# Two cross attentions on one core: where products that feed or empty one shared PSUM bank stand in the order of work

### What does this kernel compute?

```python
# x0
q = split_heads(x @ Wq + bq); k = split_heads(ctx @ Wk + bk); v = split_heads(ctx @ Wv + bv)
scores = einsum('bhqd,bhkd->bhqk', q, k) / sqrt(16)
scores = where(mask == 0, -1e9, scores)
out = einsum('bhqk,bhkd->bhqd', softmax(scores), v)
x = layernorm(x + out)
# x1: the same without a mask, then
x = layernorm(x + (out @ Wo + bo))
```

### What was edited?

In both layers the products that turn maxima for groups 2 and 3 of a sequence, and for groups 0 and 1 of the next, move from behind a unit of scores (or the maxima product ahead of one) to the middle of it, between its first bank and its second. ScalarE copies each of those rows ahead of the exponential of that unit and no longer behind it. The first two value projections of a sequence move from ahead of `attend` to behind it. The output projection of x1 goes to bank 2 and no longer to bank 7. At the start of x1 the ones are set first in the tile `k3` that the first keys go to, ahead of all other work of VectorE there, and the DMA of a context is issued ahead of those keys. No arithmetic is added or taken away.

```diff
--- before.py
+++ after.py
@@ -299,9 +299,9 @@
                         keys(s0)
                         masks(1)
                 if l in ("x0", "x1"):
+                    contexts(s0 + 2)
                     if l == "x1":
                         keys(s0)
-                    contexts(s0 + 2)
                     queries(0)
                     lower_queries(s0)
                     keys(s0 + 1)
@@ -794,21 +794,21 @@
                     queries(1, 7)
                     context_values(s0 + 2, 0, 4)
                     context_values(s0 + 2, 2, 3)
+                    max_rows(s0, 0)
                     upper_keys(s0 + 2, 0, 6)
-                    max_rows(s0, 0)
+                    max_rows(s0, 1)
                     upper_keys(s0 + 2, 1, 5)
-                    max_rows(s0, 1)
                     block_queries(s0 + 1, 0, 1, 2, 3)
                     for s in range(s0, s0 + B):
                         t = s - s0
                         even = (t - 2) // 2 if t >= 2 and t % 2 == 0 else None
                         odd = (t - 3) // 2 if t >= 3 and t % 2 else None
+                        max_rows(s, 2)
                         exponentials(s, 0)
                         if t:
                             keep_outputs(s - 1)
-                        max_rows(s, 2)
+                        max_rows(s, 3)
                         exponentials(s, 1)
-                        max_rows(s, 3)
                         if t and t + 2 < B:
                             upper_keys(s + 2, 0, 7)
                         exponentials(s, 2)
@@ -816,18 +816,20 @@
                             upper_keys(s + 2, 1, 7)
                         if t + 2 < B:
                             block_queries(s + 2, 0)
-                        exponentials(s, 3)
                         if t + 1 < B:
                             max_rows(s + 1, 0)
+                        exponentials(s, 3)
                         if t + 2 < B:
                             block_queries(s + 2, 1)
-                        exponentials(s, 4)
                         if t + 1 < B:
                             max_rows(s + 1, 1)
+                        exponentials(s, 4)
+                        if t + 2 < B:
+                            block_queries(s + 2, 2)
                         if t and t + 2 < B:
                             context_values(s + 2, 0, 7)
                         if t + 2 < B:
-                            block_queries(s + 2, 2, 3)
+                            block_queries(s + 2, 3)
                         exponentials(s, 5)
                         if t and t + 2 < B:
                             context_values(s + 2, 2, 7)
@@ -1148,13 +1150,14 @@
                 if l in ("x0", "x1"):
                     s0 = B * int(l[1])
                     if l == "x1":
+                        nc.vector.memset(xa["k3"][s0 % 3][:].bitcast(F32), 1.0).then_inc(sem("x_k3set"), 1)
                         dve.wait_ge(sem("x1_oH"), 1)
                         nc.vector.tensor_tensor(xa["oL"][:, 0], PB[:, 4, 0:ST].rearrange("p (t q) -> p t q", t=KH),
                                                 xa["oH"][:, 0].bitcast(F32), ALU.subtract).then_inc(sem("x1_oL"), 1)
                     for n in range(3):
                         nc.vector.memset(xa["q1b"][(s0 + n) % 3][:].bitcast(F32), 0.0).then_inc(sem("x_q1set"), 1)
-                        if l == "x1":
-                            nc.vector.memset(xa["k3"][(s0 + n) % 3][:].bitcast(F32), 1.0).then_inc(sem("x_k3set"), 1)
+                        if l == "x1" and n < 2:
+                            nc.vector.memset(xa["k3"][(s0 + n + 1) % 3][:].bitcast(F32), 1.0).then_inc(sem("x_k3set"), 1)
 
                     def maxima(s, heads):
 
@@ -1191,7 +1194,7 @@
                         nc.vector.tensor_tensor(xa["oL"][:].rearrange("p b t q -> p (b t q)"), PB[:, 3, 0:400],
                                                 xa["oH"][:].rearrange("p b t q -> p (b t q)").bitcast(F32), ALU.subtract).then_inc(sem("x1_oL"), 1)
 
-                    def residual(i, bank=7):
+                    def residual(i, bank=2):
                         dve.wait_ge(sem("x_xb"), B + i + 1)
                         dve.wait_ge(sem("x1_yp"), i + 2)
                         if i:
@@ -1247,7 +1250,7 @@
                     outputs(s0 + B - 1)
                     if l == "x1":
                         split_outputs(PAIRS - 1)
-                        residual(PAIRS - 1, 7)
+                        residual(PAIRS - 1)
                     moments(PAIRS - 1)
                     normalize(l, PAIRS - 1, lambda b: res[:, b])
                     keep_x(l, PAIRS - 1, 5)
@@ -1722,59 +1725,52 @@
                     values(s0 + 2, 1, 4)
                     maxima(s0, 4, 5)
                     values(s0 + 2, 2, 3)
+                    max_rows(s0, 0)
                     maxima(s0, 6, 7)
                     keys(s0 + 2, 0, 6)
                     maxima(s0, 8, 9)
-                    max_rows(s0, 0)
+                    max_rows(s0, 1)
                     keys(s0 + 2, 1, 5)
-                    maxima(s0, 10, 11)
-                    max_rows(s0, 1)
-                    maxima(s0, *range(12, XH))
+                    maxima(s0, *range(10, XH))
                     for s in range(s0, s0 + B):
                         t = s - s0
                         even = (t - 2) // 2 if t >= 2 and t % 2 == 0 else None
 
-                        def unit(n, *heads):
+                        def unit(n, heads, rows=None):
                             maxima(s + 1, *heads[0:1])
                             scores(s, n, 0)
+                            if rows is not None and rows[0] < s0 + B:
+                                max_rows(*rows)
                             maxima(s + 1, *heads[1:2])
                             scores(s, n, 1)
 
-                        unit(0, 0, 1)
+                        unit(0, (0, 1), (s, 2))
                         if t:
                             attend(s - 1, 1)
                         maxima(s + 1, 2)
-                        max_rows(s, 2)
-                        unit(1, 3)
-                        max_rows(s, 3)
+                        unit(1, (3,), (s, 3))
                         if t and t + 2 < B:
                             keys(s + 2, 0, 7)
                         maxima(s + 1, 4)
                         if t:
                             outputs(s - 1)
 
-                        unit(2, 5, 6)
+                        unit(2, (5, 6))
                         maxima(s + 1, 7)
                         if t and t + 2 < B:
                             keys(s + 2, 1, 7)
                         if l == "x1" and t >= 3 and t % 2:
-                            mix_outputs((t - 3) // 2, 7)
-
-                        unit(3, 8, 9)
-                        if t + 1 < B:
-                            max_rows(s + 1, 0)
-
-                        unit(4, 10, 11)
-                        if t + 1 < B:
-                            max_rows(s + 1, 1)
+                            mix_outputs((t - 3) // 2, 2)
+
+                        unit(3, (8, 9), (s + 1, 0))
+                        unit(4, (10, 11), (s + 1, 1))
+                        maxima(s + 1, 12)
+                        attend(s, 0)
                         if t and t + 2 < B:
                             values(s + 2, 0, 7)
-                        maxima(s + 1, 12)
-                        if t and t + 2 < B:
                             values(s + 2, 1, 7)
-                        attend(s, 0)
-
-                        unit(5, 13, 14)
+
+                        unit(5, (13, 14))
                         maxima(s + 1, 15)
                         if t and t + 2 < B:
                             values(s + 2, 2, 7)
@@ -1790,7 +1786,7 @@
                     outputs(s0 + B - 1)
                     if l == "x1":
                         turn_outputs(PAIRS - 1, 3)
-                        mix_outputs(PAIRS - 1, 7)
+                        mix_outputs(PAIRS - 1, 2)
                     turn_x(PAIRS - 1, 5)
                 if l == "f0":
                     pe.wait_ge(sem("f0_rw"), 1)
```

### Where does the old version spend its time?

One profiled execution on the slowest core, in us unless ns is written; L12 is line 12 of the kernel. 1 busy time (PEld: TensorE's weight loads), 2 busy tenths in 40 slices (PEclk: granted clock), 3 DMA queues, 4 the chain that ended last, 5 costly groups with the idle time before them and its releaser, 6 DMA issues.

```text
span 1003.5 us, 17066 instructions
## 1 busy us (share of the span) xinstructions
PE 829.5 (83%) x6496; PEld 736.0 (73%) x6496; DVE 579.4 (58%) x1126; ACT 395.1 (39%) x701; POOL 383.9 (38%) x237
## 2 busy tenths in 40 slices
PE   3989788888959699999668989877688877869994
PEld 3878667677749689999556768767576666669993
DVE  4686454445521616777576865574644546347886
ACT  3444355555543616325112122221666554413331
POOL 2532333454235204331046496971313232133431
PEclk9997879999987979999798999999899999969998
DMA  6101333242213101210100000011433221021211
GB/s 214 49 0 49 94 109 83 77 109 72 71 32 110 52 14 43 84 43 2 37 1 1 1 1 0 1 58 48 129 97 85 70 77 50 2 63 32 63 31 34
DMA packets 33144, 54.81 MB, mean 55 GB/s; under 512 B 8764, under 2 KB 25948, under 8 KB 31952
## 3 DMA queue, kind: packets, MB, share of 16 engines
q1 hardware_dynamic: 32534, 51.20, 17.8%
q10 hardware_dynamic: 542, 2.68, 0.9%
HBM read 30.34 MB, written 0.82 MB: 31 GB/s over the span
## 4 chain that ended last, share of the span: by engine, by line
PE 62%; DVE 17%; issue 8%; ACT 6%; POOL 4%; DMA 1%; SPq 1%; DVEq 0%; POOLq 0%; ACTq 0%
PE PB L1460 35%; PE PB L1626 5%; PE PB L1908 4%; PE PB L1669 4%; PE PB L1653 3%; PE PB L1654 3%; PE PB L1889 2%; PE PB L1651 2%; DVE kg L1340 1%; DVE xn L982 1%; POOL vp L555 1%; ACT q2b L762 1%; ACT ksH L659 1%; PE PB L1635 1%; PE PB L1477 1%
## 5 line engine op out<-in xcount | busy, mean ns | idle before, releaser
L1626 PE MATMUL PB<-k,q1b 128*100 128x362 f32 x256 | 93.8, 374 | 21.9 <-ACT q1b L757 8.1
L770 ACT ACTIVATE xp<-PB 128x800 f32<-128x800 f32 (+1 forms) x96 | 80.2, 837 | 79.6 <-PE PB L1654 79.2
L1171 DVE TENSOR_REDUCE xmx<-PB 100x1 fp32r<-100x361 f32 x128 | 65.2, 529 | 40.8 <-PE PB L1626 39.6
L1272 DVE TENSOR_TENSOR hL<-h,hH 128x400 fp32r<-128x400 f32 x64 | 62.9, 995 | 23.9 <-ACT hH L868 23.9
L1626 PEld LDWEIGHTS PB<-k,q1b 128*100 128x100 f32 x256 | 42.8, 169 | 44.5 <-DVE xmx L1171 13.4
L1653 PE MATMUL PB<-q1b,k 128*128 128x400 f32 (+1 forms) x192 | 68.1, 355 | 3.5 <-DVE xoL L1191 2.1
L555 POOL TENSOR_TENSOR vp<-a1v,rows 100x4096 f32<-100x4096 f32 x8 | 68.4, 8554 | 2.1 <-ACT a1v L897 2.1
L1654 PE MATMUL PB<-q2b,k 128*128 128x400 f32 (+1 forms) x192 | 66.6, 347 | 0.0
L864 ACT ACTIVATE h<-PB,cols 128x400 f32<-128x400 f32 x64 | 38.6, 604 | 64.5 <-PE PB L1460 57.0
L1460 PE MATMUL PB<-xH,slotH 128*128 128x256 f32 (+3 forms) x136 | 43.3, 318 | 25.0 <-DVE xL L1058 13.8
L1908 PE MATMUL PB<-a1pT,vp 100*128 100x100 f32 x512 | 59.0, 276 | 5.1 <-ACT a1pT L906 5.1
(11 more groups left out here) (290 smaller groups left out, 2570.0 us busy)
## 6 DMA issues: line engine op xcount, KB each, us to landing
k<-ksH SPq DMA_DIRECT2D x64, 181.0 KB, 3.1
f0raw<-we_dram SPq DMA_DIRECT2D x8, 1024.0 KB, 4.9
craw<-ctxT_dram SPq DMA_DIRECT2D x16, 384.0 KB, 3.7
k<-ksL SPq DMA_DIRECT2D x32, 181.0 KB, 3.2
f1raw<-wf_dram SPq DMA_DIRECT2D x12, 384.0 KB, 3.1
q<-qstH SPq DMA_DIRECT2D x32, 100.0 KB, 2.3
wraw<-wx_dram SPq DMA_DIRECT2D x5, 512.0 KB, 3.5
q<-qs SPq DMA_DIRECT2D x32, 50.0 KB, 2.6
```

Of the source, the lines that this page charges most:

```text
L770: nc.scalar.activation(xa["p"][0:CHUNK[c], c, 2 * gp:2 * gp + 2].rearrange("p g j q -> p g (j q)"), PB[0:CHUNK[c], bank:bank + 2, 0:2 * ST ...
L1171: ins = nc.vector.tensor_reduce(at, sc, AX.X, ALU.max)
L1272: nc.vector.tensor_tensor(f0["hL"][:, m // 8 % 2, m % 8], f0["h"][:, m % 4], f0["hH"][:, m // 8 % 2, m % 8].bitcast(F32), ALU.subtract).th ...
L1626: nc.tensor.matmul(PB[0:S, h % 2, 0:NK], xa["q1b"][s % 3][:, h % 4, h // 4], xa["k2"][s % 3][:, h // 4], start=True, stop=True).then_inc(s ...
```

### How long did it take before?

| what | value |
|---|---|
| median time of three runs | 1006.86 us |
| profiled execution: its time, its span | 1005.41 us, 1003.5 us |
| mean granted TensorE clock | 0.929 |
| TensorE matmuls busy | 829.5 us (83%) |
| VectorE, ScalarE, GpSimd busy | 579.4, 395.1, 383.9 us |
| chain of work that ended last | TensorE 62%, VectorE 17%, issue 8%, ScalarE 6% |
| probability products, L1669 | 1536 products, 39.7 us; 32 stretches of 48 |
| plain scores for the maxima, L1626 | 256 products, 93.8 us; 21.9 us idle before them |

### What was predicted before the run?

TensorE was taken to bound both cross attentions, idling in a few repeated waits. 8.5 + 12.2 + 2.8 + 4.0 - 4.6 = 22.9 us less, with 1.4 us taken off, gave 985.4 us, range 979.5 to 993.5.

### Faster or slower?

New time over old: 0.9771, so faster.

The changed kernel took 982.32 us (median of four runs, 981.22 to 986.59) beside 1006.41 us for the kernel before: a ratio of 0.9771, 95% interval 0.9743 to 0.9799, 24 us less. Its profiled execution took 981.75 us with a span of 980.0 us, 23.5 us under the span before, at the same mean granted clock, 0.929. TensorE's matmuls were busy for 826.0 us (829.5 before), so 20 of the 23.5 us are idle time.

What follows compares the result with a forecast made beforehand.

Steps and rivals of the forecast that it cites:

- the 1.4 us set aside for waits on maxima: Taken off the 22.9 us sum, for waits on maxima that surface in a tighter loop.
- Waits before keys: Both layers, TensorE before writing keys to bank 7: ten waits lose about 0.85 us each, 8.5 us; 0.2 to 0.3 stays.
- Waits before values: Both layers, TensorE before writing values to bank 7: ten waits go whole behind attend's 1.24 us, 12.2 us.
- Output projection of x1 in bank 2: In x1 the output projection no longer waits for the lower keys: 2.8 us less.
- Start of x1: First key DMAs start at about 692.8, not 696.31; of 7.8 us wait before the first maxima about 4 us goes.
- Give-back before the turned row of the next sequence: Turned maxima reach bank 7 before VectorE's lower keys leave: 0.55 to 0.6 us in eight sequences, 4.6 us lost.
- The strongest rival of the forecast: Both layers: waits return for VectorE's maxima and keys, clock falls below 0.929, ending at 1011 us; chance of slower 0.02.

### Why was the prediction right, and the terms that it had wrong?

The forecast was 985.4 us, within 979.5 to 993.5, from a sum of 22.9 us less; the kernel took 982.32 us beside 1006.41 us. The main cause of the gain is the one named: TensorE waited 20 times, 22.7 us in all, before it could write keys or values to bank 7, for a 0.48 us copy on ScalarE that empties the bank and that stood behind a 0.84 us exponential. In the changed kernel 0.3 us of that is left. What shows it as the cause is the changed kernel with only ScalarE's order put back: 1016.44 us, 34 us more, with 13.0 us of waits before keys again and 13 us of new ones before the turned rows. The rest of the 34 us goes with a lower granted clock in x1's loop, 0.96 beside 1.00. ScalarE's new order alone, with TensorE's old places, was not measured; one of the four rows moved back on TensorE alone did not bring the waits before keys and values back.

That the forecast came within 3.1 us is in part luck. By the traces' spans (23.5 us less) it had 2.7 us too little gain in the two loops and left out a cost of 3.9 us ahead of them; the 1.4 us set aside for waits on maxima were not needed, and the 1.5 us elsewhere were no effect that it had reckoned with.

**Waits before keys, forecast to fall by 0.85 us each in ten: under-sized.** One bank of scores covers the copy almost wholly, and the noted idle time of 1.11 us falls to nothing in x0: of 11.1 us before keys at most 0.3 us is left, so about 2.3 us more went than forecast. And in x0 a noted wait is not all that a stall cost, which holds for the values as well. The kernel before, at one wait before values in x0 (PEld is the weight load):

```profile
162.93 0.13 PEld L1635 LDWEIGHTS PB<-identR,xmx 100*1 100x1 f32 x2
164.33 0.19 PEld L1460 LDWEIGHTS PB<-slotH,cH 128*128 128x128 f32 x1 [1.28 <-ACT q2b L762]
```

```profile
164.34 0.39 PE L1460 MATMUL PB<-slotH,cH 128*128 128x256 f32 x1 [1.11 <-ACT q2b L762]
164.56 0.28 PE L1460 MATMUL PB<-slotL,cH 128*128 128x256 f32 x1
164.68 0.28 PE L1460 MATMUL PB<-slotH,cL 128*128 128x256 f32 x1
```

The matmul's 1.11 us is counted from the modelled end of the product before it; the weight load sat idle for 1.28 us, and the second product comes 0.22 us behind the first where the third comes 0.12 us behind the second. That makes an estimate of 1.28 + 0.10 = 1.38 us for a stall noted as 1.11 us. The Trainium skill's page "Perfetto Trace Analysis", section "Tensor Engine Instruction (MATMUL, LD_WEIGHTS)", says that the end shown for a matmul is computed and not observed; the 0.17 us between the two idle times here agrees with that. With only the values moved, x0's loop became 7.2 us shorter for five such stalls, 1.4 us each. In x1 it does not come out so well: the same move took 6.7 us off where the same reckoning gives 7.4 us (five stalls noted as 6.04 us in all), and the new bank of the output projection took 2.4 us off with two waits noted as 2.8 us. The loops gave 8.6 + 13.0 = 21.6 us where the forecast, its 4.6 us of give-back taken off, had 8.5 + 12.2 + 2.8 - 4.6 = 18.9 us.

**Waits before values, forecast at 12.2 us and to go whole, since the 1.24 us of `attend` (the products of probabilities and values) stand between: right that they go, but 0.6 us too large and not the whole reason.** The ten waits are 11.6 us in the trace of the kernel before (eight of 1.11, one of 1.35 and one of 1.36 us). With the turned maxima moved and the values left where they were, 5.6 us of the 22.7 us stayed: more than half of the 11.6 us went by moving the turned maxima alone. The move behind attend is needed for the rest, 0.3 us each in x0 and 0.7 us in x1, where the copy also has a 0.54 us copy of queries ahead of it. The changed kernel has the same queue, but hides it:

```profile
752.09 0.35 PE L1638 MATMUL PB<-identR,xmx 100*1 100x100 f32 x4
...
752.61 0.54 ACT L757 ACTIVATE q1b<-q 32x400 fp32r<-32x400 f32 x1
...
753.10 0.45 PE L1672 MATMUL PB<-xp,xv 128*32 128x100 f32 x9
753.17 0.49 ACT L762 ACTIVATE q2b<-PB 1x400 fp32r<-1x400 f32 x1
```

The row is turned at 752.44, its copy starts only at 753.17, and attend is under way over it. The Trainium skill's page "PSUM — Partial Sum Buffer", section "Engine vs sequencer instructions", says that ScalarE, VectorE and GpSimd take their instructions strictly in order. By that rule only the written order can bring such a copy forward, and this case agrees: the same copy began 0.04 us after its row where nothing stood ahead (154.17) and 0.7 us after it here.

**Output projection of x1 in bank 2, forecast at 2.8 us: right.** Both waits of 1.4 us for the lower keys are gone. With only this and the start of x1 changed, x1's loop is 2.4 us shorter.

**Start of x1, forecast at 4.0 us: right.** The key DMAs start at 684.88, 1.34 us after VectorE begins to set the ones at 683.54, and the stretch from the layer's first product to its first maxima falls from 17.3 to 13.0 us. With only the start and the bank changed it falls to 13.3 us, and the kernel took 998.66 us.

**Give-back before the turned row of the next sequence, forecast at 4.6 us in eight sequences: right in place and size.** The waits of turned rows for VectorE's lower keys rise from 0.9 us in three to 5.8 us in eight, 4.9 us more.

**Ahead of the loops: a step that was missing.** The forecast had no term for these stretches, and they cost 2.7 us in x0 and 1.2 us in x1, 3.9 us beside the 1.4 us that it had set aside for waits on maxima. TensorE reaches the second turned row while ScalarE still waits to copy the first, and that copy waits for GpSimd's query tile. Before, the products of both key halves had been issued by then; now the second half is still to come:

```profile
122.45 0.35 PE L1638 MATMUL PB<-identR,xmx 100*1 100x100 f32 x4 [1.32 <-ACT qs L743]
...
124.05 2.85 POOL L465 TENSOR_TENSOR q2b<-q,quarter 128x1600 fp32r<-128x1600 f32 x1
...
127.00 0.49 ACT L762 ACTIVATE q2b<-PB 1x400 fp32r<-1x400 f32 x1 [3.36 <-POOL q2b L465]
...
127.63 0.49 PE L1638 MATMUL PB<-identR,xmx 100*1 100x100 f32 x4 [2.98 <-ACT q2b L762]
...
127.93 0.63 PE L1463 MATMUL PB<-cH,slotH 128*128 128x362 f32 x1
```

TensorE idles for 1.32 and 2.98 us (1.78 us once before), and six products stand behind the second. They run at the lower clock: the granted clock was 0.50, 1.2 GHz, from 127.1 to 137.1 us, which the rows below show next to GB/s and DMA share (columns: stretch, its length, busy us and count of PE, PEld, DVE, ACT, POOL, then PEclk), and still 0.70 in the five us behind, where the kernel before was at 1.00 again after a stretch as long (second block).

```profile
127.10:132.10 5.00, 3.34 (x13) 2.77 (x13) 2.90 (x9) 3.27 (x7) 4.29 (x3) 0.50 0.00 0
132.10:137.10 5.00, 4.25 (x14) 2.93 (x14) 2.64 (x12) 1.06 (x3) 0.00 (x0) 0.50 0.47 93
137.10:142.10 5.00, 4.93 (x22) 4.25 (x22) 2.53 (x10) 2.23 (x4) 0.00 (x0) 0.70 0.98 304
```

```profile
128.40:133.40 5.00, 2.71 (x9) 1.34 (x9) 3.25 (x12) 3.41 (x7) 4.34 (x3) 0.50 0.00 0
133.40:138.40 5.00, 5.00 (x19) 4.71 (x20) 2.41 (x10) 1.21 (x2) 0.00 (x0) 0.52 0.83 202
138.40:143.40 5.00, 4.87 (x32) 3.84 (x31) 3.16 (x12) 3.03 (x5) 0.00 (x0) 1.00 0.86 242
```

The changed kernel with the old order ahead of the loops, and with the turned row of the next sequence behind its unit again, took 972.88 us, 9.4 us less than the changed kernel. The stretches ahead of the loops were 14.6 and 12.4 us, not 18.0 and 13.3 (15.3 and 12.1 in the kernel before), and the loops were 4.7 us shorter in x0 and 0.6 us in x1. So the order ahead of the loops cost the changed kernel time, the early turned row did so in x0, and neither was needed for the gain. The two were taken back in one run, so their shares are read from the stretches of its trace.

**The strongest rival of the forecast** was that the waits come back as waits for maxima and for keys, and that a denser TensorE is granted a lower clock. Of that only the 4.9 us for the lower keys came; waits for maxima were 10.2 us beside 10.3 us, and the mean granted clock was 0.929 both times. Where a lower clock did come, in x1's loop with ScalarE's old order, it came with more waits and not with fewer.

### What carries over to other kernels?

When the busiest engine waits again and again for a bank, look at what stands ahead of the short copy that frees it, in the order of the copying engine: here one exchange of a 0.48 us copy with a 0.84 us exponential decided over 26 us of waits, 34 us in all with a lower clock in x1, and moving the products on TensorE without it made the kernel slower than before. Move a product earlier only where its own bank is already free at the new place; two such moves of this change cost 9 us that taking them back gave again. Look at the idle time of the weight load and the spacing behind a stall as well as at the wait that is noted for the matmul: in x0 they came nearer to what removing the stall gave, in x1 the noted wait was as near.

### What did the runs show of the hardware?

A stall of TensorE in x0 cost an estimated 1.38 us where its row noted 1.11 us (weight load idle for 1.28 us, the next product 0.10 us late), and five such stalls removed gave 7.2 us. The 3.0 us stall ahead of x0's loop came with a granted clock of 0.50 for 10 us; in the kernel before, a stall of 1.8 us at the same place came with 10 us at 0.50 to 0.52 as well, and with the old order ahead of the loops and a stall of 0.7 us the five us from 131.2 us were still at 0.58. With ScalarE's old order in the loops, x1's loop had four stretches of 10 us at 0.83 between 735 and 795 us, where the changed kernel had 1.00 up to its last scores of x1.
